# Two attentions of a ViT tower: output products summed in PSUM over all pairs, token-major values moved behind the mix

### Which function is being tuned?

```python
# attention 1
xn = layer_norm(x); Q, K, V = (xn @ W.T + b for W, b in ...)      # B, T, 16, 64
gate = silu(xn @ Wg.T + bg)
def step(h, qkv):
    q, k, v = qkv
    h = alpha[None, :, :, None] * h + k[:, :, :, None] * v[:, :, None, :]
    return h, einsum('bhi,bhij->bhj', q, h)
_, o = scan(step, h0, (Q, K, V))
x = x + (o * gate).reshape(B, T, 1024) @ WO.T + bO
...
# attention 2 (its output replaces the stream; RMS norm and FFN ahead of it)
scores = einsum('bqhd,bkhd->bhqk', q, k)
scores = where(causal_mask, -inf, scores)
attn = softmax(scores, axis=-2)
z = einsum('bhqk,bkhd->bqhd', attn, v)
return z.reshape(B, S, 1024) @ W_o.T + b_o
```

### What was edited?

In both attentions the output products of all 8 pairs accumulate in PSUM banks 3 and 7 (start at the first pair, stop at the last), and VectorE adds them to `HT` once, at the end. The token-major values leave `project` and bank 7; as `values(n + 1)` they go to bank 2, which in attention 1 is the gate's, and stand behind `mix(n)` and ahead of `scores(n + 1)`. In attention 1 the one-column product for the last token's weight leaves the head of `mix` and bank 3 for the head of `scores` and the last column of bank 4; VectorE takes it in `mask`. The waits on `pair_added` are gone, and VectorE's lists are reordered to match.

```diff
@@ a0_pe (attention 1, TensorE)
                 if n:
-                    pe.wait_ge(sem("a0_vg"), n)
                     pe.wait_ge(sem("a0_prep"), n)
-                    pe.wait_ge(sem("pair_vsb"), n)
...
                     feature_major(0, 0)
                     feature_major(1, 1).then_inc(sem("a0_proj"), 1)
-                token_major().then_inc(sem("pair_vt"), 1)
+                if n:
+                    pe.wait_ge(sem("pair_vsb"), n)
                 feature_major(2, 2).then_inc(sem("a0_proj"), 1)
+
+            def values(n):
+                pe.wait_ge(sem("a0_xn"), 2)
+                pe.wait_ge(sem("a0_vg"), n + 1)
+                w = raw("a0", n)[:, 3 * C * P:4 * C * P]
+                for t in range(2):
+                    for k in range(C):
+                        pe.matmul(ps[:, 2, t * P:(t + 1) * P], XN2[:, k, t * P:(t + 1) * P], w[:, k * P:(k + 1) * P], start=(k == 0), stop=(k == C - 1))
+                for k in range(C):
+                    mm = pe.matmul(ps[:, 2, 2 * P:2 * P + 1], w[:, k * P:(k + 1) * P], XN2[:, k, N - 1:N], start=(k == 0), stop=(k == C - 1))
+                mm.then_inc(sem("pair_vt"), 1)
 
             def scores(n):
                 pe.wait_ge(sem("a0_prep"), n + 1)
+                pe.matmul(ps[:, 4, BANK - 1:BANK], const("headones"), lastp[:, n % 2:n % 2 + 1], start=True, stop=True)
                 pe.wait_ge(sem("a0_prepg"), n + 1)
...
             def mix(n):
                 pe.wait_ge(sem("pair_vsb"), n + 1)
                 if n == HP - 1:
-                    keep_clock(pe, 10)
-                pe.wait_ge(sem("pair_added"), n + 1)
-
-                pe.matmul(ps[:, 3, 0:1], const("headones"), lastp[:, n % 2:n % 2 + 1], start=True, stop=True).then_inc(sem("a0_last"), 1)
+                    keep_clock(pe, 10, bank=0)
...
                 for d in range(C):
-                    mm = pe.matmul(ps[:, 3 + 3 * d, 0:N], raw("a0", n)[:, 1024 + d * P:1024 + (d + 1) * P], og0, start=True, stop=True)
+                    mm = pe.matmul(ps[:, Y_BANKS[d], 0:N], raw("a0", n)[:, 1024 + d * P:1024 + (d + 1) * P], og0, start=(n == 0), stop=(n == HP - 1))
...
             for n in range(HP):
                 mix(n)
                 if n + 1 < HP:
+                    values(n + 1)
                     scores(n + 1)
                 output(n)
                 if n + 2 < HP:
@@ a0_dve (attention 1, VectorE)
             prep(0)
             tokens(0)
...
             mask(0)
             prep(1)
-            tokens(1)
             for n in range(HP):
                 gate(n)
                 if n + 2 < HP:
                     split(n + 2)
                 if n + 1 < HP:
+                    tokens(n + 1)
                     mask(n + 1)
                 if n >= 4:
                     f0.low_up(dve, 0, n - 4)
-                add(n)
                 if n + 2 < HP:
                     prep(n + 2)
-                    tokens(n + 2)
+            add()
@@ a1_pe (attention 2, TensorE)
                 if n:
-                    pe.wait_ge(sem("pair_vsb"), HP + n)
                     pe.wait_ge(sem("pair_qk"), HP + n)
...
                 mm.then_inc(sem("a1_proj"), 1)
+
+            def values(n):
+                if n:
+                    pe.wait_ge(sem("pair_vsb"), HP + n)
                 v = raw("a1", n)[:, 2 * C * P:3 * C * P]
                 for t in range(2):
                     for k in range(C):
-                        pe.matmul(ps[:, 7, t * P:(t + 1) * P], ...
+                        pe.matmul(ps[:, 2, t * P:(t + 1) * P], ...
...
             def mix(n):
-                pe.wait_ge(sem("pair_added"), HP + 1 + n + 1)
                 if n == HP - 1:
-                    keep_clock(pe, 7)
+                    keep_clock(pe, 7, bank=0)
                 pe.wait_ge(sem("a1_vs"), n + 1)
...
             project(0)
+            values(0)
             pe.wait_ge(sem("a1_hide"), 1)
             scores(0)
             project(1)
             for n in range(HP):
                 mix(n)
                 if n + 1 < HP:
+                    values(n + 1)
                     scores(n + 1)
                 output(n)
                 if n + 2 < HP:
@@ a1_dve (attention 2, VectorE)
             tokens(0)
             hide(0)
             values(0)
-            tokens(1)
             for n in range(HP):
+                take(n)
                 if n + 2 < HP:
                     split(n + 2)
-                take(n)
                 if n + 1 < HP:
+                    tokens(n + 1)
                     hide(n + 1)
                 for k in A1_SPARE[n]:
                     f1.low_up(dve, *k)
-                add(n)
                 if n + 1 < HP:
                     values(n + 1)
-                if n + 2 < HP:
-                    tokens(n + 2)
+            add()
```

More of the change, by code:

```diff
@@ L373, in build @@
         rs0 = ar.take("rs0", 2, T)
-        lastp, lastv, vl0 = ar.take("lastp", 2), ar.take("lastv", 1), ar.take("vl0", 2)
+        lastp, lastv, vl0 = ar.take("lastp", 2), ar.take("lastv", 2), ar.take("vl0", 2)
         E0 = -EMIN
+        Y_BANKS = (3, 7)
         def R(e):
@@ L398, in feature_major @@
                                     [x[:, k, :] for x in xs], k == 0, k == C - 1)
[L399 to L408, removed]
                     return mm
@@ L463, in output @@
                 if n == HP - 1:
-                    keep_clock(pe, 4)
+                    keep_clock(pe, 4, bank=0)
                 pe.wait_ge(sem("pair_og"), n + 1)
                 for d in range(C):
-                    mm = pe.matmul(ps[:, 3 + 3 * d, 0:N], raw("a0", n)[:, 1024 + d * P:1024 + (d + 1) * P], og0, start=True, stop=True)
+                    mm = pe.matmul(ps[:, Y_BANKS[d], 0:N], raw("a0", n)[:, 1024 + d * P:1024 + (d + 1) * P], og0, start=(n == 0), stop=(n == HP - 1))
                     if n == HP - 1 and d == 0:
@@ L600, in tokens @@
                 dve.wait_ge(sem("pair_vt"), n + 1)
-                dve.tensor_scalar(vl0[:, n % 2:n % 2 + 1], ps[:, 7, 2 * P:2 * P + 1], w[:, 1282:1283], None, ALU.add)
-                dve.tensor_tensor(vt0[n % 2], ps[:, 7, 0:2 * P].rearrange("p (a b) -> p a b", b=P), over(w[:, 1284:1284 + P], 2), ALU.add)\
+                dve.tensor_scalar(vl0[:, n % 2:n % 2 + 1], ps[:, 2, 2 * P:2 * P + 1], w[:, 1282:1283], None, ALU.add)
+                dve.tensor_tensor(vt0[n % 2], ps[:, 2, 0:2 * P].rearrange("p (a b) -> p a b", b=P), over(w[:, 1284:1284 + P], 2), ALU.add)\
                     .then_inc(sem("pair_vsb"), 1)
@@ L608, in mask @@
                     dve.copy_predicated(at0[h], const("causal").bitcast(u32), ps[:, 4 + h, 0:SCW]).then_inc(sem("a0_at"), 1)
+                dve.wait_ge(sem("pair_vsb"), n + 1)
+                dve.tensor_tensor(lastv[:, n % 2:n % 2 + 1], vl0[:, n % 2:n % 2 + 1], ps[:, 4, BANK - 1:BANK], ALU.mult).then_inc(sem("a0_lastv"), 1)
             def gate(n):
                 g = g0[n % 2]
-                dve.wait_ge(sem("a0_last"), n + 1)
-                dve.tensor_tensor(lastv, vl0[:, n % 2:n % 2 + 1], ps[:, 3, 0:1], ALU.mult).then_inc(sem("a0_lastv"), 1)
                 dve.wait_ge(sem("pair_o"), n + 1)
@@ L617, in gate, with add @@
                 dve.wait_ge(sem("a0_lastv"), n + 1)
[L618 to L630, removed]
+                dve.scalar_tensor_tensor(og0[:, N - 1:N], ps[:, 6, N - 1:N], lastv[:, n % 2:n % 2 + 1], g[:, N - 1:N], ALU.add, ALU.mult).then_inc(sem("pair_og"), 1)
+            def add():
+                dve.wait_ge(*Halves("a0").summed())
+                dve.tensor_tensor(HT[:, 0, 0:N], HT[:, 0, 0:N], ps[:, Y_BANKS[0], 0:N], ALU.add).then_inc(Halves("a0").added()[0], 1)
+                dve.wait_ge(sem("pair_y"), HP)
+                dve.tensor_tensor(HT[:, 1, 0:N], HT[:, 1, 0:N], ps[:, Y_BANKS[1], 0:N], ALU.add).then_inc(sem("pair_added"), 1)
             prep(0)
@@ L665, in a0_pool @@
                     .then_inc(sem("a0_prepg"), 1)
-        h_a0 = [Halves("a0").added(), (sem("pair_added"), HP + 1)]
+        h_a0 = [Halves("a0").added(), (sem("pair_added"), 2)]
         class Layer:
@@ L1340, in project @@
                     for k in range(C):
-                        pe.matmul(ps[:, 7, t * P:(t + 1) * P], XN2[:, k, t * P:(t + 1) * P], v[:, k * P:(k + 1) * P], start=(k == 0), stop=(k == C - 1))
+                        pe.matmul(ps[:, 2, t * P:(t + 1) * P], XN2[:, k, t * P:(t + 1) * P], v[:, k * P:(k + 1) * P], start=(k == 0), stop=(k == C - 1))
                 for k in range(C):
-                    mm = pe.matmul(ps[:, 7, 2 * P:2 * P + 1], v[:, k * P:(k + 1) * P], XN2[:, k, N - 1:N], start=(k == 0), stop=(k == C - 1))
+                    mm = pe.matmul(ps[:, 2, 2 * P:2 * P + 1], v[:, k * P:(k + 1) * P], XN2[:, k, N - 1:N], start=(k == 0), stop=(k == C - 1))
                 mm.then_inc(sem("pair_vt"), 1)
@@ L1371, in output @@
                 if n == HP - 1:
-                    keep_clock(pe, 4)
+                    keep_clock(pe, 4, bank=0)
                 pe.wait_ge(sem("pair_og"), HP + n + 1)
```

(20 more changed lines are left out.)

### What does the profiler show before the change?

The page is one execution under the profiler, slowest core; times in us unless marked ns, Lnnn a source line. Parts: engine busy times, 40 slices in busy tenths (PEclk is TensorE's granted clock), DMA queues, the critical chain, the costliest instruction groups (busy, mean ns, idle before and its releaser), DMA issues.

```text
span 622.3 us, 15769 instructions; the slowest of 8 cores (616.4 to 622.3 us)
## 1 busy us (share of the span) xinstructions
PE 588.7 (95%) x5301; PEld 546.7 (88%) x5301; DVE 409.3 (66%) x1016; ACT 309.0 (50%) x745; POOL 94.8 (15%) x119
## 2 busy tenths in 40 slices
PE   8799898999999899899999999999999899999998
PEld 7798887999999888789998864699998878989997
DVE  1677566988787467669988364489988376961101
ACT  2822224664564255547765235367655647714331
POOL 0122210025433000000000100000100065630100
PEclk9999799999999999999999999999999999999999
DMA  8714425296523025544972131027963100110970
GB/s 240 270 70 137 137 90 184 77 315 229 171 90 100 17 73 201 185 155 141 303 254 91 46 136 69 1 71 215 321 244 152 68 1 2 68 56 17 315 259 10
DMA packets 14299, 86.83 MB, mean 140 GB/s; under 512 B 1612, under 2 KB 2318, under 8 KB 6030
## 3 DMA queue, kind: packets, MB, share of 16 engines
q1 hardware_dynamic: 14222, 85.83, 41.1%
HBM read 85.62 MB, written 0.20 MB: 138 GB/s over the span
## 4 chain that ended last, share of the span: by engine, by line
PE 79%; DVE 6%; issue 6%; ACT 5%; DMA 2%; POOL 1%; DVEq 0%; ACTq 0%; SPq 0%; POOLq 0%
PE ps L289 34%; PE ps L778 5%; PE ps L1178 5%; PE ps L1896 4%; PE ps L189 4%; PE ps L428 3%; PE ps L1910 2%; PE ps L467 1%; DMA f2rowsa<-f_rows 1%; PE ps L1561 1%; PE ps L1351 1%; PE ps L406 1%; PE ps L1375 1%; PE ps L225 1%; PE ps L1341 1%
## 5 line engine op out<-in xcount | busy, mean ns | idle before, releaser
L189 PE MATMUL ps<-mean_sb 128*128 128x128 f32 x360 | 51.8, 287 | 4.1 <-DVE HT L1486 1.6
L189 PEld LDWEIGHTS ps<-mean_sb 128*128 128x128 f32 x360 | 46.7, 200 | 7.3 <-issue 7.1
L2064 DVE TENSOR_TENSOR_SCAN hb<-dA,h,ps 128x256 f32<-128x256 f32 x64 | 42.4, 724 | 8.6 <-ACT dA L1986 4.7
L1304 POOL TENSOR_TENSOR HT<-HT,f0scaled 128x516 f32<-128x516 f32 x8 | 32.3, 4040 | 85.1 <-DVE f0scaled L1237 85.1
L1203 ACT ACTIVATE f0raw<-ps 128x516 f32<-128x516 f32 x36 | 21.9, 608 | 37.7 <-PE ps L289 36.3
L1208 ACT ACTIVATE f3hid<-ps,vecs 128x130 f32<-128x130 f32 x64 | 20.1, 366 | 32.9 <-PE ps L778 32.9
L1896 PE MATMUL ps<-dg,dt 128*128 128x256 f32 x128 | 34.0, 392 | 1.8 <-DVE hb L2064 0.8
L1235 DVE SCALAR_TENSOR_TENSOR f3scaled<-ps,vecs,f3rows 128x130 f32<-128x130 f32 x14 | 4.3, 348 | 40.9 <-PE ps L1178 33.1
L778 PE MATMUL ps<-XN,ring 128*128 128x130 f32 x256 | 30.0, 275 | 0.3 <-DVE XN L254 0.3
L1178 PE MATMUL ps<-f3hid,ring 128*128 128x130 f32 x256 | 30.0, 274 | 0.0
L778 PEld LDWEIGHTS ps<-XN,ring 128*128 128x128 f32 x256 | 29.2, 190 | 0.5 <-issue 0.5
(11 more groups left out here) (774 smaller groups left out, 2072.5 us busy)
## 6 DMA issues: line engine op xcount, KB each, us to landing
ring<-in_w_f_up SPq DMA_DIRECT2D x33, 1024.0 KB, 6.6
ring<-in_w_f_dn SPq DMA_DIRECT2D x25, 1024.0 KB, 9.6
ring<-in_w_a SPq DMA_DIRECT2D x8, 706.0 KB, 17.0
ring<-in_w_a SPq DMA_DIRECT2D x8, 577.5 KB, 5.6
f2rowsb<-f_rows SPq DMA_DIRECT2D x1, 2193.0 KB, 19.3
f2rowsa<-f_rows SPq DMA_DIRECT2D x1, 1548.0 KB, 11.7
f1rowsb<-f_rows SPq DMA_DIRECT2D x1, 1032.0 KB, 12.7
ring<-in_w_a SPq DMA_DIRECT2D x1, 1024.0 KB, 15.4
```

Source lines behind the costliest of these rows:

```text
L189: pe.matmul(ps[:, bank, 0:P], x, x, start=True, stop=True)
L1304: pool.tensor_tensor(self.h[:, :, 0:w], self.h[:, :, 0:w], self.scaled[u % 2], ALU.add).then_inc(self.sem("added"), 1)
L2064: ins = dve.tensor_tensor_scan(hb3[q % HB][:, i, :], dA3[q % DA][:, i, :], state_in(q)[:, i, :], h03[:, ct, n:n + 1], ALU.mult, ALU.add)
```

### What were the times without the change?

| | |
|---|---|
| time, median of 3 executions | 623.5 us (621.66 to 624.13) |
| the profiled execution's own time | 623.86 us |
| its span on the slowest core (core 1) | 622.3 us |
| spans of the eight cores | 616.4 to 622.3 us |
| busy: TensorE matmul, VectorE, ScalarE, GpSimd | 95%, 66%, 50%, 15% |
| share of the chain that ended last: TensorE, VectorE, ScalarE | 79%, 6%, 5% |
| pairs of attention 1 in the chain | about 29.3 to 94.5 us |
| pairs of attention 2 in the chain | about 213.8 to 265.8 us |

### What was predicted before the run?

The prediction took TensorE to bound the loop in both attentions. Its terms were 623.5 + 7.7 - 0.8 + 1.5 = 631.9 us, about 632, with a range of 626 to 637 us.

### Did it help?

The kernel now needs 3.1% more time.

The changed kernel takes 643.1 us (median) against 623.2 us for the kernel before on the same chip: the ratio is 1.031, with a 95% interval from 1.028 to 1.035. It is 20 us slower, where 8.5 us had been forecast. In some runs an execution was disturbed, so medians can mislead; the ratios here leave such executions out, and times of the experiments are the ratio times 623.2 us; the changed kernel counts with 642.6 us in this way.

A forecast was written before the change was run, and what follows sets the result against it.

The forecast's parts named there:

- Attention 2: In attention 2's loop, the mix would wait for VectorE's scaled values: 1.1 us for each of seven pairs, 7.7 us.
- The 0.8 us forecast to come back at the end: In attention 2's last pair, mix and filler products would start without waiting for the 0.76 us add: 0.8 us back.
- The adds: In the middle of both attention loops, removing VectorE's adds, 0.76 us for a pair, would buy nothing.
- Attention 1: In attention 1, values waiting for the gate's activation and the one-column product before the scores: 0.2 us a pair, 1.5 in all.
- The other side of the forecast: In the loops, VectorE without adds would run ahead and close the short gaps, ending near 620 us; faster got 0.08.

### Why was the forecast half the size?

**What the time is made of.** The main cause is the new place of the values. In attention 2 they left the place where they hid the softmax: with attention 1 put back whole, attention 2's change alone cost 9.2 us, and with the values of attention 2 alone back in the projection the kernel took 631.1 us instead of 642.6. The other 10.2 us are attention 1's (642.6 against 632.4 with attention 1 put back whole). There the first values were put behind ScalarE's table load, a wait for the gate's activation: freed of it alone, the kernel took 639.2 us; with both edits, attention 2's values back and the first values freed, 629.4. So that wait is worth 1.7 to 3.4 us of the whole, with intervals of about 2 us on each time. The last 6 us, as the traces have it, are slightly dearer pairs of attention 1, and stops inside its scores with the low clock behind them.

**Attention 2: right in its mechanism, too small in size.** The forecast said that the mix would have to wait about 1.1 us in a pair for VectorE's scaled values, because the values had been what TensorE did meanwhile. The trace shows 1.09 us in a pair of the middle. Yet a pair got 1.36 us longer (7.17 us in the changed kernel, 5.81 before), because the new order costs a little on both sides of the wait: the first eight products of the values take 1.09 us behind the mix instead of 0.89, and the mix takes 0.88 us behind its wait instead of 0.82. The seven pairs cost 9.6 us instead of the 7.7 forecast. The 0.8 us forecast to come back at the end measured 0.85. On cores whose clock fell after the first mix's wait of 2.0 us, more came on top: on core 0 the second scores came 8.64 us behind the first and the third 8.25 behind those, at a granted clock of 0.50 from 224 to 228 us, while core 5, with the same wait, kept 1.00 and took 7.17 each time, 2.6 us less in all.

**The adds: right.** Forecast as worth nothing inside the loop; with the values of attention 2 back in place and the products still accumulating, the stretch took 171.1 us instead of 171.3, and a pair 5.91 us instead of 5.81.

**Attention 1: the step that failed.** The forecast read one pair in the middle of the loop, where the gate's product and the mix cover the gate's activation, counted 0.2 us for each pair, 1.5 us in all (seven pairs would be 1.4, eight 1.6), and took the first pair to be like the others. For the pairs in the middle 0.2 us was about right: from the second to the sixth scores, four pairs, 0.5 us on core 5 and 0.9 on core 4. But the first pair has no mix ahead of its values, and its gate's activation stands behind a table load of 1.28 us. TensorE waited 2.1 us there, and its clock fell to half until about 40 us: on core 5 the second scores came 6.3 us later than in the kernel before. Nothing of the halved clock was in the sum, and nothing of the stops told next. So the term of 1.5 us measured 10.2 (642.6 against 632.4 with attention 1 put back). The rows to look at were those of the first pair, not of a steady one.

**The stops: not in the sum.** The kernel before already stops once in the sixth scores on seven of eight cores, and pays for it with the halved clock. In the changed kernel six cores stop again in the seventh. On core 5 the chain of waits shows both:

```profile
73.88 1.90 PE ps L431 x59
75.78 1.64 issue
77.43 0.39 PE ps L431 x5
77.82 1.67 PE ps L467 x4
79.49 3.13 PE ps L289 x18
...
85.13 1.03 PE ps L431 x45
86.16 1.71 issue
87.87 1.49 PE ps L431 x19
89.36 2.01 PE ps L467 x4
```

The output product (L467) takes 1.06 us at the full clock and up to 2.01 us here, and the eighth scores come 11.39 us behind the seventh instead of 7.50. That is 3.9 us from a stop of 1.71 us. What TensorE waits for there shows in the DMA records. The queue that the profile calls "instruction" moves 45 packets of 16 KiB in the span, one to about 257 of TensorE's 11570 instructions, waits counted. On core 5 of the changed kernel it moved one from 75 to 78 us (packets, MB, share of 16 engines), where little else was moved:

```profile
q8 instruction: 1, 0.02, 1.9%
q1 hardware_dynamic: 4, 0.00, 0.1%
```

This packet began at 75.20 us and ended at 76.13, and TensorE went on at 77.43. The traces of the kernel before, of the changed one and of the six kernels of the experiments hold 68 such stops of over 0.5 us in attention 1's scores. Each ends 2.2 to 3.0 us after a packet of this queue began and 1.2 to 1.6 us after it ended. All lie at one of two places of TensorE's list: behind 1979 instructions, with either order of attention 1, or 256 to 257 further on, with the new one alone. In the kernel before, the packet ahead of the first place began 2.3 to 2.8 us before TensorE ran on there, on the seven cores that stop, and 5.4 us before on the one that doesn't. So the stops are waits for instructions that were fetched late; what makes a fetch begin late was not settled. The Trainium skill, page "Runtime: NRT & Kernel Launch", section "Instruction fetch mechanics", says that instructions are fetched in blocks of 16 KiB, 256 instructions, and that crossing a block is mostly hidden. The trace agrees: the packets have this size, the stops are a block apart, and of the ten packets on the changed kernel's core 5 from 28 to 99 us two came with a stop. In one execution of a kernel with the new order of attention 1 but seven of its weight refills held back, the packet ahead of the second place began 4.1 to 5.5 us before TensorE ran there on all cores, instead of the 2.2 to 3.0 us of the new order beside weight transfers, and the second stop was gone; the first was still there on all cores.

**The other side of the forecast**, that VectorE would run ahead without its adds and close the gaps, did not come about: VectorE's shorter list let the softmax start no sooner, since its maxima wait for TensorE's scores (in a pair of the middle VectorE stood idle for 0.72 us until they were done, 0.54 in the kernel before).

### What carries over to other kernels?

Work of TensorE that stands between a product and the wait for another engine's answer is not free to move, even where it is busy in both places: it hides that answer's latency, so look for what will stand there instead. When a wait is added to every turn of a loop, read the first turn by itself; it has neither the cover of the turn before nor its tables loaded. And price an idle stretch of TensorE with the slow clock behind it, which here cost as much again as the wait or more on the cores where the clock fell. Where idle time is put down to no engine and returns at the same place of the program, compare it with the packets of the instruction queue.

### What did the runs show of the hardware beyond that?

An idle stretch of about 2 us of TensorE halved the granted clock on some cores and not on others: the first mix of attention 2 waited 2.0 us on cores 0 and 5 of one execution, and the clock went to 0.50 on core 0 and stayed at 1.00 on core 5. Shorter ones did the same: ahead of the first scores of the kernel before, the clock fell to 0.50 behind a wait of 1.13 us on core 3 and stayed at 1.00 behind 1.27 us on core 5. With both edits and the weight refills held back, core 7 stopped for 1.20 us in the sixth scores, and from these to the seventh it took 12.09 us instead of the 7.76 from the fifth to the sixth, so 3.1 us of the 4.3 lost came from the clock. The Trainium skill, page "TensorE: Matmul & The Clock Gate", Part 1, tells of two levels only, 1.2 and 2.4 GHz; the stretches that lie wholly in one state show 0.50 or 1.00, which agrees.

Holding the refill of seven weight buffers back to the end of attention 1 in the kernel before cost next to nothing: 623.8 us against 623.3 in one execution.
